# A one-core cross-attention chain: three fixed work items move a step later, and four small matmuls join larger ones

## The diff under test

VectorE's remainder of K and Q, ScalarE's middle part and GpSimd's lower part each come one step later from step 1 on, and VectorE takes the remainder ahead of its other hops of that step. The image chain from its third stage on, its root, its exponential and the hop WT are each a step or more later. In layer 0 the keys of all 16 image tokens stand behind the value weights in one tile (`wv_keys`, 176 columns), so that the four matmuls for the similarity columns (L874) fall away and the value matmuls (L868) have 176 columns in place of 160; ScalarE copies from the new places.

```diff
@@ -67,6 +67,7 @@
 HROWS = [32, 32, 32, 64]
 NIP0 = 4
 COLS = D + 1 + NIP0
+CV = C + B * NIP0
 RING = 4
 TEXT_BANKS = (4, 6, 7)
 
@@ -167,9 +168,9 @@
     "filling": dict(K=[1], Q=[3], V=[13], M=[16]),
     "before": dict(K=[1], Q=[5], NORM=[7], VIP=[7]),
     "first": dict(K=[2], VW=[6, 10], VIP=[8], V=[11], M=[4, 13], Q=[18]),
-    "text": dict(FULL=[0], PT=[4], K=[2], LATE=[3, 5], SEM=[6], SEMT=[8], V=[11], M=[13], AT=[8], WT=[14], OUT=[16],
+    "text": dict(FULL=[0], PT=[4], K=[2], LATE=[3, 5], SEM=[6], SEMT=[8], V=[11], M=[13], AT=[8], WT=[15], OUT=[16],
                  EARLY=[16, 19], Q=[18]),
-    "after text": dict(FULL=[0], PT=[4], K=[1], LATE=[2, 3], SEM=[6], SEMT=[7], V=[11], M=[14], AT=[9], WT=[14], OUT=[16],
+    "after text": dict(FULL=[0], PT=[4], K=[1], LATE=[2, 3], SEM=[6], SEMT=[7], V=[11], M=[14], AT=[9], WT=[15], OUT=[16],
                        EARLY=[17, 18], Q=[18]),
     "steered": dict(FULL=[0], PT=[4], K=[1], LATE=[4, 4], SEM=[5], SEMT=[6], V=[14, 18], M=[13], AT=[7], OUT=[10],
                     EARLY=[16, 18], Q=[17]),
@@ -256,8 +257,8 @@
 
 
 
-IMAGE_DVE = [(4, 1), (5, 0), (7, 0), (7, 1), (8, 0), (8, 1), (9, 0), (11, 0), (11, 1), (12, 0), (12, 1)]
-IP_ROOT, IP_EXP = 6, 10
+IMAGE_DVE = [(4, 1), (5, 0), (8, 1), (9, 0), (9, 1), (10, 0), (10, 1), (12, 0), (12, 1), (13, 0), (13, 1)]
+IP_ROOT, IP_EXP = 7, 11
 
 
 FIRST, LAST = -3, SLOTS
@@ -267,6 +268,12 @@
 
     s = step // H
     return hops(s)[step % H] if FIRST <= s <= LAST else []
+
+
+def parts_at(step):
+
+    return [key for back in (0, 1) if (step - back >= 0) == (back == 1)
+            for key in hops_at(step - back) if key[0] in ("K", "Q")]
 
 
 def hop_banks(s):
@@ -372,7 +379,9 @@
         wo = sb("wo", [HALF, NL, 2, C])
         bo = sb("bo", [HALF, NL, 2])
         wk = [sb(f"wk{l}", [P, len(SEGS[l]), 2, C]) for l in range(NL)]
-        wv = [sb(f"wv{l}", [P, len(SEGS[l]), 2, C]) for l in range(NL)]
+        wv = [None] + [sb(f"wv{l}", [P, len(SEGS[l]), 2, C]) for l in range(1, NL)]
+        wvip = sb("wvip", [P, 2, C])
+        wv_keys = sb("wv_keys", [P, 2, CV])
         spatial = sb("spatial", [P, QT])
 
         segmask = sb("segmask", [P, 3, KT, 4])
@@ -859,21 +868,16 @@
                 elif kind == "V":
                     if part == 0:
                         if b == 0:
-                            pe.wait_ge(loaded_w[l], 16)
+                            pe.wait_ge(loaded_w[l], 16 if l else 32)
                         begin(key)
                     pairs = list(enumerate(v_parts(l)[key[2]]))
                     cut = (len(pairs) + 1) // 2
                     for i, (c, g) in pairs[cut:] if part else pairs[:cut]:
                         for e in range(2):
-                            ins = mm(out[:, i * C:(i + 1) * C], ctxT[:, e, b * T + c * P:b * T + (c + 1) * P],
-                                     wv[l][:, g, e, :], start=(e == 0), stop=(e == 1))
-                    if l == 0 and part == 1:
-
-                        for c in range(KT):
-                            for e in range(2):
-                                ins = mm(out[:, 2 * C + c * NIP0:2 * C + (c + 1) * NIP0],
-                                         ctxT[:, e, b * T + c * P:b * T + (c + 1) * P],
-                                         ctxT[:, e, (b + 1) * T - NIP0:(b + 1) * T], start=(e == 0), stop=(e == 1))
+                            columns = wv[l][:, g, e, :] if l else wv_keys[:, e, :]
+                            n = columns.shape[1]
+                            ins = mm(out[:, i * n:(i + 1) * n], ctxT[:, e, b * T + c * P:b * T + (c + 1) * P],
+                                     columns, start=(e == 0), stop=(e == 1))
                 if part == 1:
                     ins.then_inc(hop_full, 1)
 
@@ -919,13 +923,13 @@
                                                       attn[:, qt, half * HALF:(half + 1) * HALF], ident[:])
                 elif kind == "VIP":
 
-                    pe.wait_ge(loaded_w[0], 16)
+                    pe.wait_ge(loaded_w[0], 32)
                     out = begin(key)
                     for half in range(2):
                         for e in range(2):
                             keys = ip_keys[:, e, 2 * NIP0 * s:2 * NIP0 * (s + 1)].rearrange("p (b n) -> p b n", b=2)
                             ins = mm(out[0:HALF, 2 * half * HALF:2 * (half + 1) * HALF],
-                                     wv[0][:, 1, e, half * HALF:(half + 1) * HALF],
+                                     wvip[:, e, half * HALF:(half + 1) * HALF],
                                      keys.unsqueeze(2).broadcast_to([P, 2, H, NIP0]), start=(e == 0), stop=(e == 1))
                 elif kind == "VW":
                     if s == 0:
@@ -1115,7 +1119,7 @@
                     act.wait_ge(hop_full, n + 1)
                     copy(attnT[:].rearrange("p h q -> p (h q)"), src[0:HALF]).then_inc(hop_taken[hb], 1)
                 elif kind == "V":
-                    act.wait_ge(hop_full, n + 1)
+                    act.wait_ge(hop_full, full_of(key))
                     buf = vals[PATTERN[l]]
                     if key[2] == 0:
                         act.wait_ge(vals_zeroed, 3 if l == 3 else 2)
@@ -1125,15 +1129,16 @@
                         elif s >= B + 2:
 
                             act.wait_ge(o_full, quads_done(s - 1))
+                    n = C if l else CV
                     for i, (c, g) in enumerate(v_parts(l)[key[2]]):
                         k = 9 * place_of(l, g)
                         ins = copy(buf[:, s % 2, c, :, k:k + D],
-                                   src[:, i * C:(i + 1) * C].rearrange("p (h d) -> p h d", h=H),
+                                   src[:, i * n:i * n + C].rearrange("p (h d) -> p h d", h=H),
                                    segmask[:, PATTERN[l], c, g:g + 1])
                     if l == 0:
                         for c in range(KT):
                             ins = copy(buf[:, s % 2, c, :, 9:9 + NIP0],
-                                       src[:, 2 * C + c * NIP0:2 * C + (c + 1) * NIP0].unsqueeze(1)
+                                       src[:, c * CV + C + b * NIP0:c * CV + C + (b + 1) * NIP0].unsqueeze(1)
                                        .broadcast_to([P, H, NIP0]), segmask[:, 0, c, 0:1])
                     ins.then_inc(hop_taken[hb], 1)
                 elif kind == "VW":
@@ -1186,7 +1191,8 @@
                     for name, dst in (("segmask", segmask), ("ident", ident), ("identb", identb),
                                       ("spatial", spatial), ("bo", bo), ("ipmask", ipmask)):
                         act.dma_start(dst[:], t[name]).then_inc(loaded_const, 16)
-                    act.dma_start(wv[0][:], t["wv0"]).then_inc(loaded_w[0], 16)
+                    act.dma_start(wv_keys[:], t["wv_keys"]).then_inc(loaded_w[0], 16)
+                    act.dma_start(wvip[:], t["wvip"]).then_inc(loaded_w[0], 16)
                 for h, keys in enumerate(hops(s)):
                     u = h % 4
                     n = s * H + h
@@ -1207,9 +1213,8 @@
                                 hop(key)
                             keys = keys[-1:]
                             square_norm(*done)
-                    for key in hops_at(s * H + h - 1):
-                        if key[0] in ("K", "Q"):
-                            middle_part(key)
+                    for key in parts_at(s * H + h - 1):
+                        middle_part(key)
                     if (s, h) == (-2, 5):
                         for b in range(2, B):
                             load_ctx(act, b)
@@ -1520,8 +1525,10 @@
                         for key in hops_at(s * H + h - stage):
                             if key[0] == "T":
                                 normalise(key, stage)
+                    for key in parts_at(s * H + h):
+                        hop(key)
                     for key in keys:
-                        if key[0] != "T":
+                        if key[0] not in ("T", "K", "Q"):
                             hop(key)
                     for step, *part in splits(s):
                         if step == h:
@@ -1610,10 +1617,10 @@
                         place_values(placed // H, placed % H // 2)
                     if steered_by_pool(s * H + h):
                         steer(s, h)
+                    for key in parts_at(s * H + h - 2):
+                        lower_parts(key)
                     for key in hops_at(s * H + h - 2):
-                        if key in plan.split:
-                            lower_parts(key)
-                        elif key[0] == "T" and layer(key[1]) > 0:
+                        if key[0] == "T" and layer(key[1]) > 0:
                             sum_softmaxes(key)
                 if s == 2 * B:
 
@@ -1661,7 +1668,13 @@
     }
     for l, n in enumerate(names):
         arrays[f"wk{l}"] = np.stack([rows(by_half(w(l, x))) for x in n["k"]], 1)
-        arrays[f"wv{l}"] = np.stack([rows(w(l, x)) for x in n["v"]], 1)
```

(7 more changed lines are left out.)

## What the kernel has to compute

```python
# layer 0, per batch and head; text = ctx[:252], ip = ctx[252:]
probs_t  = softmax(q @ k_t.T * scale)
text_out = probs_t @ v_t
qsem     = l2norm(probs_t @ text)              # 256 wide
sem      = qsem @ l2norm(ip).T                 # the similarity
probs_ip = softmax(q @ k_ip.T * scale + 0.5 * sem) * spatial
x        = (text_out + probs_ip @ v_ip) @ W_out + b_out + x
# layers 1 to 3: softmax attention over 2, 2 and 4 token segments, outputs summed,
# each with its own projections; layer 1 adds a full-width similarity to its second segment
```

## The kernel as it stood

| | before |
|---|---|
| median of three runs, us | 652.47 (649.3 to 654.83) |
| profiled execution, us | 651.21 |
| its span, us | 649.4 |
| PE / PEld / DVE / ACT / POOL busy, us of the span | 552.4 / 361.3 / 390.0 / 385.0 / 153.4 |
| PE / DVE / ACT busy in 80 to 160 us (layer 0), us of 80 | 76.33 / 42.32 / 49.39 |
| PE / DVE / ACT busy in 320 to 400 us (layer 1), us of 80 | 62.35 / 65.29 / 54.65 |
| PE / DVE / ACT busy in 480 to 560 us, us of 80 | 72.19 / 60.69 / 49.81 |
| chain that ended last: PE / DVE / ACT / issue / DMA | 60% / 20% / 9% / 5% / 4% |

### One profiled run, no edit

How to read it: one execution, slowest core, us unless ns; L and a number is a source line. 1 busy time by engine, 2 the same in 40 slices (tenths; PEclk the granted TensorE clock), 3 DMA queues, 4 the chain that set the end, 5 groups by cost and what they waited for, 6 DMA issues and landing times.

```text
span 649.4 us, 12322 instructions
## 1 busy us (share of the span) xinstructions
PE 552.4 (85%) x4116; PEld 361.3 (56%) x4116; DVE 390.0 (60%) x1588; ACT 385.0 (59%) x963; POOL 153.4 (24%) x259
## 2 busy tenths in 40 slices
PE   8276999989989989997677868889899899888884
PEld 4144776667667766765345445445565555554542
DVE  1366555454355445535866899886876878778121
ACT  2124455576567557646755777785755766656661
POOL 6101001100110011002335475740411201112021
PEclk9665899999999999999897999797998999999997
DMA  4957510530360022002205052423624425210000
GB/s 130 236 116 181 128 35 22 127 90 8 69 173 31 9 66 61 9 16 66 47 24 107 9 112 46 97 66 70 132 60 82 108 62 116 70 32 3 26 11 10
DMA packets 61057, 46.43 MB, mean 71 GB/s; under 512 B 4265, under 2 KB 59369, under 8 KB 60997
## 3 DMA queue, kind: packets, MB, share of 16 engines
q1 hardware_dynamic: 58469, 43.62, 29.3%
q10 hardware_dynamic: 2528, 2.04, 1.1%
HBM read 28.03 MB, written 17.61 MB: 70 GB/s over the span
## 4 chain that ended last, share of the span: by engine, by line
PE 60%; DVE 20%; ACT 9%; issue 5%; DMA 4%; POOL 2%; SPq 0%; DVEq 0%; POOLq 0%; ACTq 0%
PE bank L806 21%; DVE negmax L1266 8%; PE bank L814 8%; PE bank L728 5%; PE bank L835 5%; PE bank L776 4%; PE bank L868 4%; PE bank L712 4%; ACT probs L1040 3%; DVE bank L1293 2%; PE bank L783 2%; DMA qstack<-q_dram 2%; DVE bank L1281 2%; DVE rest L1403 2%; PE bank L911 1%
## 5 line engine op out<-in xcount | busy, mean ns | idle before, releaser
L1266 DVE TENSOR_REDUCE negmax<-bank 128x2 f32<-128x154 f32 (+5 forms) x640 | 202.0, 368 | 25.3 <-PE bank L712 24.9
L1040 ACT ACTIVATE probs<-bank 128x512 f32<-128x512 f32 x280 | 153.7, 595 | 53.8 <-PE bank L728 35.8
L806 PE MATMUL bank<-early_late,probs 128*128 128x269 f32 x640 | 167.4, 403 | 9.8 <-DVE parts_out L1304 9.1
L806 PEld LDWEIGHTS bank<-early_late,probs 128*128 128x128 f32 x640 | 116.5, 191 | 45.2 <-DVE parts_out L1304 17.8
L1073 ACT ACTIVATE bank<-bank 128x256 f32<-128x256 f32 x160 | 59.4, 371 | 72.4 <-PE bank L806 71.6
L728 PE MATMUL bank<-qstack,kstack 54*128 54x256 bf16 (+1 forms) x640 | 65.4, 282 | 35.4 <-ACT probs L1040 14.0
L712 PE MATMUL bank<-kstack,qstack 48*128 48x256 bf16 x640 | 67.6, 289 | 16.7 <-DMA qstack<-q_dram 10.7
L728 PEld LDWEIGHTS bank<-qstack,kstack 54*128 54x128 bf16 (+1 forms) x640 | 20.0, 95 | 87.3 <-ACT probs L1040 44.2
L1565 POOL TENSOR_TENSOR early_late<-vals_wide,colscale 128x26 f32<-128x26 f32 x80 | 17.0, 235 | 202.8 <-PE bank L806 201.9
L1304 DVE COPY parts_out<-bank 128x13 f32<-128x13 f32 x160 | 24.3, 166 | 67.1 <-ACT bank L1073 66.5
L1587 POOL TENSOR_TENSOR steered<-steered,semk 128x512 f32<-128x512 f32 x40 | 51.3, 1284 | 53.9 <-ACT steered L1020 53.9
(11 more groups left out here) (117 smaller groups left out, 684.4 us busy)
## 6 DMA issues: line engine op xcount, KB each, us to landing
kstack<-k_dram SPq DMA_DIRECT2D x32, 240.0 KB
qstack<-q_dram SPq DMA_DIRECT2D x32, 240.0 KB, 4.8
k_dram<-ksplit SPq DMA_DIRECT2D x16, 240.0 KB, 3.4
q_dram<-qsplit SPq DMA_DIRECT2D x16, 240.0 KB, 2.4
k_dram<-ksplit SPq DMA_DIRECT2D x16, 160.0 KB, 2.7
q_dram<-qsplit SPq DMA_DIRECT2D x16, 160.0 KB, 2.0
early_late<-in_text SPq DMA_DIRECT2D x4, 512.0 KB
early_late<-in_text SPq DMA_DIRECT2D x4, 496.0 KB
```

What stands on the lines that cost most here:

```text
L806: ins = mm(out[:, 0:E + COLS], probs[:, n % 8, c, qt * P:(qt + 1) * P], text[:, batch(s) % 2, n % RING, c, 0:E + COLS], start=(c == 0), st ...
L1040: nc.scalar.activation(probs[:, n % 8].rearrange("p c q -> p (c q)"), source, ACT.Exp, scale=SCALE).then_inc(probs_ready, 1)
L1266: return nc.vector.tensor_reduce(dst[:, :, g:z], src[:, :, lo:hi].rearrange("p s (g k) -> p s g k", g=z - g), AX.X, ALU.max, negate=True)
```

## Forecast, written ahead of the run

TensorE was taken to set the pace in layer 0 and after layer 1, a chain of waits through VectorE in layer 1. Credits 4 + 5 + 1.5 less 2 made 8.5 us less: 644 us, range 635 to 653.

## Timing with the edit

Run time went up by 1.5%.

The kernel became slower: median 663.26 us (658.85 to 665.01) beside 651.76 us (649.3 to 654.83) before, four runs each, ratio 1.015 with a 95% interval of 1.009 to 1.0209. The profiled execution took 665.01 us. Lines of its page: the span and busy time by engine.

What follows compares the result with a forecast made beforehand.

Steps and rivals of the forecast that it cites:

- waits for the root: Layer 0: VectorE's waits for the root matter only where TensorE waits for VectorE's copies; within a 1.5 us credit.
- The joined columns: Layer 0: 32 similarity matmuls go, 4.6 us of TensorE time, less 0.5 us for wider value matmuls; credited 4 us.
- wider value products: Layer 0: 16 value matmuls each take a tenth of 315 ns longer, giving back 0.5 us.
- The later remainder in layer 0: Layer 0: VectorE's shorter waits for ScalarE's high copy help only where TensorE waits for copies; 1.5 us, root's waits included.
- The later remainder behind layer 0: After 320 us: VectorE no longer waits 14.6 us for ScalarE's high copy, part returning as another wait; credited 5 us.
- the queries' lateness: Queries' parts reach DRAM about 1.4 us later, their reading back already on the chain at 435 us; charged 2 us.
- The way to the other side: Eight later slots: short queries' slack costs TensorE 11 us, about 658 us in all; slower by over 1% given 0.10.

Runs made afterwards that it cites:

- the filler run: The whole change plus three 512-column matmuls ahead of step 10's scores in slot 4; 666.12 us beside 654.19 for the kernel before, ratio 1.0124.

## Looking back

### Why the prediction was wrong

The prediction was 644 us, 635 to 653; the kernel takes 663.26 us.

**The main cause was not in the sum at all.** The prediction named the moved image chain of layer 0 only in passing, as waits for the root that matter little, and gave its new place no price. The later half of that chain is what made the kernel slower. Everything of the change but the moved chain is no slower than before (652.95 us beside 654.19, ratio 0.9969, interval 0.9927 to 1.0011); with the moved chain it is 663.26 us beside 651.76, ratio 1.015. Split further: with the root alone moved, 652.5 us (ratio 0.9996); with the exponential, the last stages and the transposes of the image weights (WT) moved, 666.72 us (ratio 1.0259), both beside 655.77 us.

What the traces show of it is this. WT now stands directly ahead of the output projection, whose first half waits for ScalarE's copy of WT. TensorE waits for that copy 4.3 us in four places, before 0.7 us in one. The longest, 1.9 us, falls in the slot behind layer 0. From step 14 of that slot to step 2 of the next the kernel took 28.30 us at a granted clock of 0.52, before 19.55 us at 0.91. All three kernels that moved both halves of the chain, or its tail, and had no filler took 28.3 to 28.6 us there at 0.52; the four kernels with the tail at its old place took 19.6 to 24.0 us at 0.57 to 0.91.

How much of this is the lower clock and how much the waits is settled only in part. Over layer 1, which grew by 13.6 us (131.41 to 144.97) at a granted clock of 0.78 instead of 0.90, TensorE was busy 16.4 us longer with the same matmuls and idle 2.8 us less than before. But its clock was low there without the late tail too: with the joined columns and the later remainders alone it was 0.57 in that stretch and 0.79 over layer 1, and the kernel was no slower than before. Beside that kernel the late tail added 4.4 us in the stretch, 2.0 where TensorE waits for WT's copy and 2.4 in the next slot's first steps, where the clock stayed low. Three more matmuls in an earlier gap of the slot held the clock up to step 14 and won nothing, since the wait for WT came all the same, and the clock was 0.50 behind it. Why the clock falls stays open; a filler in the wait for WT itself wasn't tried, and the exponential, the last stages and WT were moved only together.

The wait for the root that the move was meant to hide did go, and another took its place: in slots 1 to 3 VectorE's waits of 7.2 us for the root are gone in the whole change, and its waits for the result of the image chain's exponential rose from 3.1 to 7.9 us.

**The joined columns: right.** The prediction credited 4 us. Alone they took 651.0 us beside 654.19, ratio 0.99 (0.9836 to 0.9963), which is a gain of 2.4 to 10.7 us. The prediction counted 16 wider value products where the trace has 32, but each took only 14 ns longer (313 against 299 ns at the median), so that its 0.5 us for them comes out all the same.

**The later remainder in layer 0: right in sign, mis-sized.** The prediction gave it 1.5 us, together with the root's waits, on the ground that VectorE has room there and only the copies for which TensorE waits matter. Slots 1 to 3 fell from 185.70 us with the joined columns alone to 178.65 us with the later remainders too, 7.05 us. VectorE's average load hid how much those copies matter: they release TensorE's banks of text products, and TensorE waited 9.1 us for them with the joined columns alone, as before, and 3.6 us with the later remainders too.

**The later remainder behind layer 0: wrong.** The prediction credited 5 us of the 14.6 us for which VectorE waited for ScalarE's copy, less 2 us for the queries' lateness. Those waits did go (the keys' from 5.3 to 3.4 us, the queries' out of the list), but another wait took more than their place. In layers 2 and 3, from the joined columns alone to the columns with the later remainders, VectorE's waits before the remainder fell by 7.7 us and its waits for TensorE's scores rose by 13.6 us; the difference is the 5.9 us by which these layers grew (215.42 to 221.33 us). In layer 1, where the prediction saw the wait on the chain, TensorE was idle 3.3 us less, but its matmuls were busy 7.7 us longer at a granted clock of 0.79 instead of 0.85, and the layer took 139.46 us instead of 135.09. (The matmuls that the prediction read there as the output projection are the query projection; their weights in the trace are `wq`.)

The way to the other side that the prediction named, short slack of the queries in all eight later slots at 11 us, was a real mechanism, but smaller: with the later remainders TensorE waited 5.0 us for the queries' reading back in layers 2 and 3, in three places, and with the joined columns alone not at all there. It is not what made the kernel slower: with the remainders and without the moved chain the kernel took its old time.

### What to carry to other kernels

In a fixed schedule, price every shift of a producer by what its consumer's engine does between the two: here a step's distance was worth 1.98 us of matmuls that covered a copy, and without it TensorE stood idle 0.81 us for that copy. Check distances in issue order, not by the table of steps; a job whose first half is issued a step early has a step less than the table says. Before counting a wait that leaves one engine as a gain, look whether a transfer behind it is near its deadline and whether the engine that it then waits for has time to give: here, in layers 2 and 3, the queries' reading back was near its deadline, and TensorE had no time to give.

### What the hardware showed

The root costs ScalarE two table loads of 1.28 us in each slot with an image chain, one ahead of it and one back to the exponential; the root started 0.02 us behind its load. ScalarE in slot 2 of the whole change:

```profile
190.40 1.28 ACT L1081 ACT_TABLE_LOAD   x1
191.70 0.24 ACT L1081 ACTIVATE nrm<-nrm 128x40 f32<-128x40 f32 x1
191.95 1.28 ACT L1044 ACT_TABLE_LOAD   x1
193.25 1.08 ACT L1044 ACTIVATE probs<-bank 128x512 f32<-128x512 f32 x2
```

With the root a step later these stand between TensorE's similarity product and ScalarE's copy of it; in a stage with one bank for small jobs the next transposes waited 1.7 us for that copy. The root's shift alone still moved the whole kernel by nothing that could be measured (ratio 0.9996). The Trainium skill, "ScalarE: Activation LUTs", section "What ACT_TABLE_LOAD costs", gives 1283 ns for a load, and the trace agrees.

The granted clock had two levels in these stretches, 1.2 and 2.4 GHz, and cost what rows at each level show: the sixteen value products behind the scores of step 14 took 1.07 us with the clock up (the filler run) and 1.94 us with it down (the whole change). The Trainium skill, "TensorE: Matmul & The Clock Gate", section "HAM oscillation — how this bites in real kernels", says that waits between groups of matmuls can throw the clock back each time. The filler run fits that, with the clock at 1.00 in steps 10 and 11 and at 0.50 behind the wait for WT; what I hadn't expected is that the whole change then stayed low for half a slot in which TensorE was busy 25.27 of 28.30 us.
